# Graph network, edge aggregation: waits per pair of sums and per message in place of waits per half turn

**Profiler page.** How to read it: one execution, slowest core, us unless ns; L and a number is a source line. 1 busy time by engine, 2 the same in 40 slices (tenths; PEclk the granted TensorE clock), 3 DMA queues, 4 the chain that set the end, 5 groups by cost and what they waited for, 6 DMA issues and landing times. The chain is left out here.

```text
span 11028.9 us, 145548 instructions
## 1 busy us (share of the span) xinstructions
PE 5999.5 (54%) x32219; PEld 5168.2 (47%) x32219; DVE 5097.5 (46%) x17184; ACT 1562.8 (14%) x3639; POOL 6345.6 (58%) x6901
## 2 busy tenths in 40 slices
PE   5555566655555536927777763333555556853333
PEld 4445455544445423616666643333444446733322
DVE  6666655554444411865555533333412114733334
ACT  0000133332000001920000000000222224720000
POOL 6666576776666672025555536666466666736665
PEclk7777787877777768558888876655776667975555
DMA  2111211112333312005555531111565556531111
GB/s 76 42 44 44 60 44 45 44 45 65 90 90 90 90 39 73 1 22 159 161 162 161 159 95 44 44 44 45 124 160 155 155 158 142 151 108 46 46 46 48
DMA packets 651439, 941.58 MB, mean 85 GB/s; under 512 B 253820, under 2 KB 427892, under 8 KB 650812
## 3 DMA queue, kind: packets, MB, share of 16 engines
q0 software_dynamic: 252288, 606.77, 20.5%
q1 hardware_dynamic: 299360, 328.15, 9.6%
q10 hardware_dynamic: 99548, 4.42, 0.8%
HBM read 794.65 MB, written 144.18 MB: 85 GB/s over the span
## 5 line engine op out<-in xcount | busy, mean ns | idle before, releaser
L392 POOL DMA_INDIRECT gat_message<-t_h,all_src x832 | 792.7, 953 | 649.5 <-PE gat_window L546 420.9
L2226 POOL DMA_INDIRECT eh_message<-t_q,all_position x896 | 848.4, 947 | 523.8 <-issue 242.1
L392 POOL DMA_INDIRECT sage_message<-t_x,all_src x832 | 880.9, 1059 | 430.8 <-issue 231.7
L392 POOL DMA_INDIRECT block_message<-t_rel,all_src x832 | 788.1, 947 | 579.6 <-issue 234.7
L546 PE MATMUL gat_window<-gat_hot,gat_message 128*128 128x128 f32 x6656 | 945.8, 310 | 317.2 <-DVE gat_hot L404 162.5
L392 POOL DMA_INDIRECT rgcn_message<-t_rel,all_src x832 | 789.7, 949 | 563.7 <-issue 238.9
L392 POOL DMA_INDIRECT block_message<-in_x,all_src x832 | 825.6, 992 | 461.6 <-issue 223.5
L546 PEld LDWEIGHTS gat_window<-gat_hot,gat_message 128*128 128x128 f32 x6656 | 921.0, 225 | 341.7 <-issue 330.4
L392 POOL DMA_INDIRECT sage_message<-t_s,all_src x832 | 791.3, 951 | 457.2 <-issue 222.6
L546 PE MATMUL sage_window<-sage_hot,sage_message 128*128 128x128 f32 x3328 | 618.7, 371 | 609.1 <-DVE first_acc L468 590.6
L546 PEld LDWEIGHTS sage_window<-sage_hot,sage_message 128*128 128x128 f32 x3328 | 600.7, 284 | 627.3 <-issue 447.6
(11 more groups left out here) (478 smaller groups left out, 13565.2 us busy)
## 6 DMA issues: line engine op xcount, KB each, us to landing
eh_window<-t_p SPq DMA_DIRECT2D x896, 64.0 KB
t_hidden<-eh_hidden SPq DMA_DIRECT2D x112, 512.0 KB
sc_rows<-t_hidden SPq DMA_DIRECT2D x112, 512.0 KB
eh_low_rows<-t_low SPq DMA_DIRECT2D x112, 256.0 KB
t_rel<-n_h SPq DMA_DIRECT2D x49, 512.0 KB, 2.6
eh_message<-t_q,all_position POOLq DMA_INDIRECT x896
block_message<-in_x,all_src POOLq DMA_INDIRECT x832
sage_message<-t_x,all_src POOLq DMA_INDIRECT x832
```

The lines of the kernel that those rows point to most:

```text
L392: pool.indirect_dma_start(message[u][:], None, table, bass.IndirectOffsetOnAxis(ap=index[:, it * U + u:it * U + u + 1], axis=0)).then_inc( ...
L2226: pool.indirect_dma_start(message[:, u, :], None, m.t_q, bass.IndirectOffsetOnAxis(ap=m.dst[:, it * U + u:it * U + u + 1], axis=0)).then_i ...
```

**Timings so far.**

| what | value |
|---|---|
| median time | 11044.2 us |
| profiled execution, its own time / span | 11030.76 / 11028.9 us |
| GpSimd busy | 6345.6 us (58%) |
| TensorE matmul busy | 5999.5 us (54%) |
| VectorE busy | 5097.5 us (46%) |
| ScalarE busy | 1562.8 us (14%) |
| mean granted TensorE clock | 0.717 |
| gathers of the passes (line 392), first to last start | block0 33.2 to 1292.0, sage1 1360.5 to 2603.6, sage2 2716.2 to 3923.9, gat 4947.5 to 6382.6, rgcn 6500.0 to 7736.1, block3 9772.6 to 10966.5 us |
| mean of one gather on GpSimd | 992, 1059, 951, 953, 949, 947 ns |

**Task.**

```python
h_sum = segment_sum(feat[src], dst)                      # block 0, 128 wide, with the degree
agg   = segment_sum(x[src], dst)                         # sage 1, 128 wide; sage 2, 256 wide
out   = segment_sum(alpha[:, :, None] * h[src], dst)     # gat: 2 heads x 256, self loops too
agg   = segment_sum(xt[etype, src] / count, dst)         # rgcn, 4 relations, 128 wide
out   = segment_sum(h[edge_type, src] * edge_weight, dst)  # block 3, 8 relations, 128 wide
```

**Modification.** One counter `tile_done`, raised by TensorE after every tile, takes the place of `window_ready` and the two `half_used`. GpSimd waits before each gather until the tile that used this buffer a turn ago is done. TensorE waits before each pair of tiles until VectorE has added the pair that used this bank 8 tiles ago. All passes put two windows into one bank, VectorE waits for both sums of the bank, and the self terms (and fused terms) get a bank of their own. The waits at the half turns are gone.

```diff
@@ -327,24 +327,20 @@
     n = e.passes
     e.passes += 1
     hots0, e.hots = e.hots, e.hots + (T + HU) * heads
-    half0, done0, used0 = n * ITERS, n * ITERS * (U - 2), n * T
+    turns0, done0, used0 = n * ITERS, n * T, n * T + HU
     with ExitStack() as ctx:
         sb, pb, sem = place(nc, ctx, phase)
         message = [sb(f"message{u}", [P, row]) for u in range(U)]
         hot = sb("hot", [P, U, heads * P])
-        paired = slots or sorts
-        if paired:
-            banks = [pb(f"windows{k}", [P, 2, outs, P]) for k in range(HU // 2)]
-            ps = [banks[k // 2][:, k % 2] for k in range(HU)]
-        else:
-            ps = [pb(f"window{k}", [P, outs, P])[:] for k in range(HU)]
+        banks = [pb(f"windows{k}", [P, 2, outs, P]) for k in range(HU // 2)]
+        ps = [banks[k // 2][:, k % 2] for k in range(HU)]
         cleared, zeros_ready, written = sem("cleared", "zeros_ready", "written")
         zeros = sb("zeros", [P, P * 4]) if clears_tables else None
         blank = sb("blank", [P, P, REC]) if slots else None
         order = EdgeSlots(nc, m, sb, pb, sem) if slots else None
         sort = EdgeSort(nc, m, sorts, sb, pb, sem) if sorts else None
         own_rows, own_hot = (sb("own_rows", [P, row]), sb("own_hot", [P, heads * P])) if own else (None, None)
-        ps_own = ps[HU - 1]
+        ps_own = pb("own_sums", [P, 2, P])[:, 0:outs] if own or fuses else None
         own_in, own_hot_ready, own_made, own_used = sem("own_in", "own_hot_ready", "own_made", "own_used")
         weights_in = sem("weights_in")
         block = ctx.enter_context(nc.Block())
@@ -386,9 +382,8 @@
         def _(pool):
             for it in range(ITERS):
                 for u in range(U):
-                    h, k = divmod(u, HU)
-                    if k == 0 and half0 + it > 0:
-                        pool.wait_ge(e.half_used[h], half0 + it)
+                    if it > 0:
+                        pool.wait_ge(e.tile_done, done0 + (it - 1) * U + u + 1)
                     pool.indirect_dma_start(message[u][:], None, table,
                                             bass.IndirectOffsetOnAxis(ap=index[:, it * U + u:it * U + u + 1], axis=0)).then_inc(e.gathered[u], 16)
             if sorts:
@@ -432,6 +427,8 @@
                 nc.vector.memset(blank[:, :, 1:2], float(ROWS)).then_inc(zeros_ready, 1)
                 order.prepare(dve)
                 order.count_first(dve)
+            if turns0 == 0:
+                nc.vector.memset(m.norm[:], 0.0).then_inc(e.window_used, HU)
             if clear:
                 nc.vector.memset(m.acc[:, 0:outs, :], 0.0).then_inc(cleared, 1)
                 dve.wait_ge(cleared, 1)
@@ -445,8 +442,6 @@
                 for u in range(U):
                     h, k = divmod(u, HU)
                     if k == 0:
-
-                        dve.wait_ge(e.half_used[1 - h], half0 + it + h)
                         base = bases(nc, m.base, it * U + u, DVE)
                     if counts is not None and u % 2 == 0:
                         order.count(dve, counts, u // 2)
@@ -455,12 +450,7 @@
                     if of_sort is not None:
                         sort.spread(dve, of_sort[0], of_sort[1] * U + u)
                     one_hot(bass.ds(it * U + u + HU, 1), (u + HU) % U)
-                    last_of_bank = u | 1 if paired else u
-                    if last_of_bank % HU == HU - 1:
-                        dve.wait_ge(e.half_used[h], half0 + it + 1)
-                    else:
-                        dve.wait_ge(e.window_ready, done0 + it * (U - 2) + last_of_bank + 1 - h)
-
+                    dve.wait_ge(e.tile_done, done0 + it * U + (u | 1) + 1)
                     dve.wait_ge(e.window_used, used0 + it * U + u)
                     window = m.acc[:, 0:outs, bass.ds(base[k], P)]
                     if nodes_too and own and u == 10:
@@ -523,9 +513,9 @@
 
             def turn(it, nodes_too, counts=None, ranks=None, of_sort=None):
                 for u in range(U):
-                    h, k = divmod(u, HU)
-                    if k == 0:
-                        pe.wait_ge(e.window_used, used0 + it * U + u)
+                    k = u % HU
+                    if u % 2 == 0:
+                        pe.wait_ge(e.window_used, used0 + it * U + u + 2 - HU)
                     if counts is not None and u % 2 == 1:
                         order.add_up(pe, counts, u // 2)
                     if ranks is not None:
@@ -536,10 +526,8 @@
                         own_terms(it)
                     if nodes_too and fuses and u == HU:
                         fuse(it)
-                    if nodes_too and u == U - 1:
-                        pe.wait_ge(own_used, it + 1)
                     pe.wait_ge(e.hot_ready, hots0 + (it * U + u + 1) * heads)
-                    pe.wait_ge(e.gathered[u], 16 * (half0 + it + 1))
+                    pe.wait_ge(e.gathered[u], 16 * (turns0 + it + 1))
                     for b in range(blocks):
                         for j in range(heads):
                             f = (j * blocks + b) * P
@@ -548,7 +536,7 @@
                     if degree:
                         last = nc.tensor.matmul(ps[k][:, 1, :], m.ones[:], hot[:, u, :], start=True, stop=True)
 
-                    last.then_inc(e.half_used[h] if k == HU - 1 else e.window_ready, 1)
+                    last.then_inc(e.tile_done, 1)
 
             if slots:
                 with pe.Fori(0, G, 1) as it:
@@ -2775,8 +2763,7 @@
     def __init__(self, sem):
         self.passes, self.hots = 0, 0
         self.gathered = [sem(f"gathered{u}") for u in range(U)]
-        self.half_used = [sem(f"half_used{h}") for h in range(2)]
-        self.hot_ready, self.window_ready, self.window_used = sem("hot_ready", "window_ready", "window_used")
+        self.hot_ready, self.tile_done, self.window_used = sem("hot_ready", "tile_done", "window_used")
 
 
 def gnn_blocks(nc, a):
```

**Effect.** The edit saved 2.5% of the run time.

| | before | after |
|---|---|---|
| median, us (4 runs each, same chip) | 11043.78 | 10762.6 |
| ratio, 95% interval | | 0.9747 [0.973, 0.9764] |
| profiled execution, its own time / span | 11030.76 / 11028.9 | 10761.99 / 10760.2 |
| GpSimd busy | 58% | 59% |
| TensorE matmul busy, mean granted clock | 54%, 0.717 | 57%, 0.707 |

The account below looks back on a forecast made before the run. GpSimd's gathers were taken to bound the edge passes, 832 of 1.25 us or 1043 us each, plus 1252 us of stalls in all. Winning back 850 us gave 11044 - 850 = about 10190 us, range 9900 to 10600.

Parts of the forecast that it names:

- All of GpSimd's stalls, 1252 us, can be won: Six edge passes: GpSimd's waits for refillable buffers total 1252 us; most should go, an estimated 850 us coming back.
- A buffer is used 14.5 to 16.7 us after its gather, so with 20 us at hand it is free in time: Message buffers: use comes 14.5 us after issue, about 16.7 in attention; reuse after 20.0 us, so most stalls go.
- The attention pass gains: Attention pass: 420.9 us in 102 stalls, mean 4.1 us; about 16.7 us to use, under 20, so most should go.
- The gathers may land at a fixed rate, so that more in flight only queue: Rival on gathers: fixed landing rate, not fixed delay; with pair waits it ends near 11100 us; slower given 0.03.
- The pair waits cost little: Paired sums: a sum waiting for its neighbour adds little; the rival had about 0.3 us in part of 2496 pairs.
- Not slower: Whole kernel: chance 0.94 of being faster by over 0.2%, 0.03 within 0.2%, 0.03 slower.

**Why the prediction was wrong.**

**The main cause.** The passes over the edges do not end at what GpSimd needs for its gathers, 1.25 us each, but at 1.43 to 1.50 us per tile, since TensorE's "tile done" is delayed while GpSimd issues gathers. After the change only 0.4% of the tiles of the sage2 pass are reported within 0.02 us of their matmuls' end, while without gathers practically all are. With the gathers of the sage2 pass cut loose from its tiles, so that GpSimd never waited and TensorE multiplied a constant tile, a tile took 11.2 us; after the last gather it took 0.69 us. The rgcn pass took 480 us without gathers and 480 us with plain transfers from SyncE into the same buffers, against 1193 us with gathers. What looked like waste, GpSimd waiting for tiles, is time in which TensorE gets its reports out: in the sage2 pass after the change GpSimd's stalls are 17% of the time and hold 59% of the reports. The kernel gives and takes between the two, and five of six passes stood within 0.1 us per tile of this floor before the change.

Point by point:

- *All of GpSimd's stalls, 1252 us, can be won.* This is the step that failed. Of 1332 us that GpSimd stood idle in the six passes (stretches over 0.5 us between gathers) 1129 us are left after the change, in 717 shorter stretches in place of 469, and the six passes got 292 us shorter, not 850. The floor of a pass was put at 832 gathers of 1.25 us, 1043 us, a number read where GpSimd ran unhindered for eight gathers; nothing had shown that TensorE's reports could keep up with that, and they can't. Even where no gather waited for a tile, 832 of them took 1139 us.
- *A buffer is used 14.5 to 16.7 us after its gather, so with 20 us at hand it is free in time.* The 14.5 us were read rightly. The 16.7 us for the attention pass were too low, since two of GpSimd's stalls lie in that time and the prediction made only one of them longer: the trace of the kernel before has a median of 18.9 us there, which leaves 1.1 us of the 20 and not 3.3. And the time isn't fixed. After the change a buffer comes round again after a median 23.6 us in the sage2 pass and 24.0 us in the attention pass. This fits a GpSimd that issues more densely and so holds up the very reports it then waits for: in sage2 36% of the reports came within 0.02 us of their record before the change, 0.4% after it.
- *The attention pass gains.* Right: 1435 to 1245 us, 190 of the 292 us that the six passes lost. It was the one pass far above the floor (1.73 us per tile), and its granted clock rose from 0.85 to 0.93. The pass needs both parts of the change: on a chip where the kernel before takes 11143 us, GpSimd waiting per message alone made the kernel 0.4% faster, TensorE waiting per pair alone 1.1%, and the attention pass stood at 1399 and 1388 us, against 1264 with both. This agrees with a ring of two grouped waits, either of which holds the other up; the ring itself was not taken apart further.
- *The gathers may land at a fixed rate, so that more in flight only queue.* The rival was right that there is a fixed rate, and wrong about what has it. Gathers land 2.2 to 3.3 us after their issue before and after, with 1.5 to 2.2 in flight, and on their own run at 1.37 us each.
- *The pair waits cost little.* Nothing contradicts it, but it wasn't isolated: sage1 and block0 had pairs before, and sage2, which got them, is 1.8 us shorter.
- *Not slower.* Right: 0.9747, with 0.973 to 0.9764.

The profile had some of the evidence beforehand. Five passes, with 64 or 128 KB and two or four matmul records per tile, took almost the same 1.44 to 1.51 us, which the busy times of TensorE, VectorE and the transfers do not explain. And in sage2 VectorE waited 2.2 us at a time ("remote") for tiles whose matmul records had ended at 3304.51:

```profile
3299.66 4.85 PE L546 MATMUL sage_window<-sage_hot,sage_message 128*128 128x128 f32 x31
...
3306.89 0.42 DVE L468 TENSOR_TENSOR first_acc<-first_acc,sage_window 128x256 f32 x1 [2.24 <-remote]
...
3309.74 0.42 DVE L468 TENSOR_TENSOR first_acc<-first_acc,sage_window 128x256 f32 x1 [2.23 <-remote]
```

What stays open is how a gather holds up TensorE. The gaps between reports are multiples of about 0.7 us, and under unbroken gathers a tile costs 11.2 us with four matmul records and 5.6 us with two, so the cost seems to follow TensorE's instructions. The passes in which gathers and tiles wait for each other do better than this (1.43 us per tile with 0.18 us of added gap per gather), and a pause of 0.75 us after each eighth gather did not reproduce it (5.05 us), while one after every gather brought the tile to 0.99 us. Whether it is the descriptor writing, or how the queue is served, was not tried, nor were plain transfers issued by GpSimd.

**What to carry to other kernels.**

Before a wait is removed, ask what the waiting engine does next and whom that disturbs: when several stages of different work all take the same time per step, something outside the busy rows sets it, and a floor computed from one engine's unhindered pace isn't yet a floor. Test it cheaply by cutting the two streams apart (constant operand, no cross waits) and looking at each alone. Where TensorE and gathers of GpSimd must run together, fewer gathers (not tried here), or plain transfers from another engine where the rows are contiguous (0.58 us per tile in the rgcn pass), may be worth more than deeper buffering. Spacing the gathers by 0.75 us of other work does not pay in these passes: a gather then took 1.99 us, more than the 1.43 to 1.50 us that a tile takes now.

**What the hardware showed that I had not expected.**

- TensorE's rows say when it took up its work, not when others learn of it. The Trainium skill, "Perfetto Trace Analysis", section "Summary: the profiler window per engine type", has TensorE's window from prefetch start to an estimated end. The trace agrees: records of eight tiles ended at 3308.18 while VectorE still waited for their reports at 3311.83. The wait of the consumer is the surer clock.
- With gathers without gaps and nothing waiting for them, TensorE was busy for 97 of 1050 us and its granted clock stayed at 0.50 (1.2 GHz); after the last gather it was busy for 403 of 490 us at 0.97. In block3, where gathers and tiles wait for each other, it was 0.54 after the change.
- A fill by GpSimd slows VectorE instead: with a 0.75 us fill in place of each gather the addition of block3 took a mean 389 ns, against 281 ns in rgcn of the same run, and the building of its one-hot matrix 594 against 340 ns. With a fill after each gather single additions of sage2 took 1.26 us in place of 0.42. The Trainium skill, "GPSIMD Engine Reference", section "1. Specifications", has GpSimd's access to SBUF shared with VectorE for some VectorE instructions. The trace agrees that VectorE's work takes longer beside the fills, and the 281 ns stood unchanged beside the plain transfers. Which of VectorE's instructions lost the time, the rows do not part: the rows of an addition and of the one-hot matrix built before it overlap and end together.
